# Products with the values in fp32, and one copy of the turned probabilities, in three self attentions

**Profiler page.** The page is one execution under the profiler, slowest core; times in us unless marked ns, Lnnn a source line. Parts: engine busy times, 40 slices in busy tenths (PEclk is TensorE's granted clock), DMA queues, the critical chain, the costliest instruction groups (busy, mean ns, idle before and its releaser), DMA issues.

```text
span 271.7 us, 5532 instructions; the slowest of 8 cores (267.9 to 271.7 us)
## 1 busy us (share of the span) xinstructions
PE 237.6 (87%) x1929; PEld 192.4 (71%) x1929; DVE 177.6 (65%) x447; ACT 154.0 (57%) x430; POOL 29.8 (11%) x70
## 2 busy tenths in 40 slices
PE   1997999999999999974896997999878799899885
PEld 0765778769999999762673866888766566568664
DVE  2655589856889988668758984433563754689620
ACT  2291288825677787549634995426380191379622
POOL 0002200023001000012013540100100100100010
PEclk9998899869999999996759899899999997999999
DMA  6999999999399999999000000000000000000000
GB/s 149 244 217 267 301 281 263 316 308 276 88 321 298 295 308 317 307 315 324 17 2 1 2 2 0 0 2 1 0 2 0 0 4 0 0 2 4 1 2 17
DMA packets 23035, 35.70 MB, mean 131 GB/s; under 512 B 1960, under 2 KB 19568, under 8 KB 22384
## 3 DMA queue, kind: packets, MB, share of 16 engines
q1 hardware_dynamic: 22464, 34.82, 43.9%
q10 hardware_dynamic: 544, 0.52, 0.6%
HBM read 35.23 MB, written 0.11 MB: 130 GB/s over the span
## 4 chain that ended last, share of the span: by engine, by line
PE 56%; DVE 16%; issue 12%; ACT 8%; POOL 5%; DMA 2%; SPq 0%; POOLq 0%; DVEq 0%; ACTq 0%
PE ring L655 8%; PE attn_out L843 6%; PE ring L800 5%; PE ring L832 5%; ACT P L962 4%; PE turned L741 4%; PE turned L631 4%; PE ring L714 3%; PE attn_out L777 3%; PE ring L823 3%; PE attn_out L807 3%; PE ring L722 2%; DVE negm L1286 2%; DVE P_turned L1313 2%; PE ring L669 2%
## 5 line engine op out<-in xcount | busy, mean ns | idle before, releaser
L962 ACT ACTIVATE P<-ring,negm 112x112 f32<-112x112 f32 (+1 forms) x80 | 34.7, 448 | 20.5 <-DVE negm L1286 20.0
L741 PEld LDWEIGHTS turned<-ident,P 112*125 112x125 f32 (+1 forms) x208 | 28.6, 177 | 16.3 <-DVE P_turned L1313 6.9
L741 PE MATMUL turned<-ident,P 112*125 112x112 f32 (+1 forms) x208 | 36.2, 289 | 4.1 <-DVE P_turned L1313 2.9
L1286 DVE TENSOR_REDUCE negm<-ring 112x1 f32<-112x375 f32 (+1 forms) x44 | 24.3, 560 | 8.1 <-PE ring L722 5.3
L1313 DVE TENSOR_TENSOR P_turned<-turned,P_turned 125x336 f16<-125x336 f32 (+1 forms) x44 | 23.4, 531 | 4.6 <-ACT P_turned L983 4.1
L1067 POOL TENSOR_TENSOR nrm<-mv,neghalf 112x1 f32<-112x1 f32 x11 | 6.4, 580 | 172.9 <-DVE mv L1141 172.9
L983 ACT ACTIVATE P_turned<-turned 125x336 f16<-125x336 f32 (+1 forms) x44 | 20.8, 475 | 1.4 <-PE turned L741 1.3
L962 ACT ACTIVATE P<-ring,negm,dmul 112x112 f32<-112x112 f32 (+1 forms) x32 | 17.6, 563 | 6.9 <-POOL negm L1075 6.9
L714 PE MATMUL ring<-keys_context_plain,keys_self 128*112 128x375 f16 x96 | 20.0, 328 | 0.3 <-DVE keys_self L1232 0.2
L631 PE MATMUL turned<-causal,ident 112*112 112x448 bf16 x73 | 19.8, 398 | 0.0
L962 ACT ACTIVATION_READ_ACCUMULATOR P<-ring,negm 112x1 f32 x80 | 16.8, 209 | 0.0
(11 more groups left out here) (203 smaller groups left out, 538.3 us busy)
## 6 DMA issues: line engine op xcount, KB each, us to landing
late_w<-in_L_xattn_e_w_dram SPq DMA_DIRECT2D x12, 1024.0 KB, 13.7
ff_w<-in_L_xattn_e_w_dram SPq DMA_DIRECT2D x2, 1024.0 KB, 12.5
attn_w<-in_L_xattn_e_w_dram SPq DMA_DIRECT2D x2, 1024.0 KB, 11.1
late_w<-in_L_xattn_wkv_dram SPq DMA_DIRECT2D x1, 2048.0 KB, 13.6
ff_w<-in_L_xattn_ff_w_dram SPq DMA_DIRECT2D x1, 2048.0 KB, 14.1
rows<-in_rows_dram SPq DMA_DIRECT2D x1, 1680.0 KB, 18.0
ff_w<-in_L_xattn_ff_w_dram SPq DMA_DIRECT2D x1, 1024.0 KB, 17.5
attn_w<-in_L_xattn_wq_dram SPq DMA_DIRECT2D x1, 1024.0 KB, 15.6
```

The lines of the kernel that those rows point to most:

```text
L741: last = pe.transpose(TP[j % 2][0:w, i * T:(i + 1) * T], P[0:T, j % NP, i * w:(i + 1) * w], ident[0:T, 0:T])
L962: last = act.activation(P[0:T, j % NP, cs], frm[0:T, cs], ACT.Exp, bias=negm[:, j % 4, i:i + 1], scale=scale, accum_out=sums[:, parity(L), ...
L1286: dve.tensor_reduce(negm[:, j % 4, 0:L.per], src, AX.X, ALU.max, negate=True).then_inc(s["max_done"], 1)
```

**Starting point.**

| | before |
|---|---|
| time, median of 3 runs | 273.61 us (273.46 to 273.71) |
| profiled execution: its own time | 273.49 us |
| its span on the slowest core | 271.7 us |
| TensorE busy (matmul) | 237.6 us, 87% |
| VectorE busy | 177.6 us, 65% |
| ScalarE busy | 154.0 us, 57% |
| mean granted TensorE clock, the two dies | 0.952 and 0.943 |

**Task.**

```python
scores = jnp.einsum('bhqd,bhkd->bhqk', q, k) * scale
scores = jnp.where(causal_mask, scores, -jnp.inf)
w = jax.nn.softmax(scores, axis=-1)
out = jnp.einsum('bhqk,bhkd->bhqd', w, v)      # the products that change
x = x + out.transpose(0, 2, 1, 3).reshape(b, s, h * d) @ wo + bo
```

**Modification.** In the plain and the wide self attentions VectorE copies the turned probabilities out of PSUM once as fp32, and the values likewise. ScalarE has no part in either any more. The products with the values take both in fp32, one for each head. The 16-bit buffers are read as fp32 in place; an offset keeps the 16-bit parts of the other attentions in the same end of that buffer.

```diff
-        vS = values_self[0:T]
+        vS = values_self[0:T].rearrange("p a n -> p (a n)").bitcast(F32)
...
-        PTI = PT[:].bitcast(BF16)
+        PTI, PTF = PT[:].bitcast(BF16), PT[:].bitcast(F32)
...
+        def turned_at(L):
+            return 8 * T - (1 if L.quant else 2) * L.per * L.chunks * T
...
 TensorE, av:
+                            if not L.cross and not L.quant:
+                                last = pe.matmul(O[half][0:T, ho * L.hd:(ho + 1) * L.hd], PTF[0:T, j % NT, i * T:(i + 1) * T], vS[:, vs],
+                                                 start=True, stop=True)
+                                continue
                             terms = [(0, 0)] if L.quant else [(0, 0), (0, 1), (1, 0)]
...
 ScalarE:
-                    elif kind == "ve":
-                        wait_full(act, ("v", L.name))
-                        act.activation(vS[:, 0, 0:D], ring_bank(("v", L.name))[0:T, 0:D], ACT.Copy).then_inc(s["part_done"], 1)
...
-                    elif kind == "v2e":
-                        i, = a
-                        wait_full(act, ("v2", L.name, i))
-                        act.activation(vS[:, 0, i * D:(i + 1) * D], ring_bank(("v2", L.name, i))[0:T, 0:D], ACT.Copy
-                                       ).then_inc(s["part_done"], 1)
...
-                    elif kind == "te" and not L.quant:
+                    elif kind == "te" and not L.quant and L.cross:
...
 VectorE:
-                    elif kind in ("ve", "vce", "v2e"):
+                    elif kind in ("ve", "v2e"):
+                        ringkey, i = ({"ve": "v", "v2e": "v2"}[kind], L.name) + a, a[0] if a else 0
+                        wait_full(dve, ringkey)
+                        dve.tensor_copy(vS[:, i * D:(i + 1) * D], ring_bank(ringkey)[0:T, 0:D]).then_inc(ring_mark(ringkey), 1)
...
-                        if not L.quant:
+                        if not L.quant and not L.cross:
+                            dve.wait_ge(s["tp_done"], j + 1)
+                            if j >= NT:
+                                dve.wait_ge(s["av_done"], j - NT + 1)
+                            ins = dve.tensor_copy(PTF[0:T, j % NT, 0:w], src)
+                        elif not L.quant:
```

More of the change, by code:

```diff
@@ L291, in __init__ @@
         self.xb = self.order(lambda k, L: k == "xb")
-        self.part = self.order(lambda k, L: k == "v2e" or k in ("ve", "kce", "vce") and not L.quant or k == "q" and L.cross and not L.quant)
+        self.part = self.order(lambda k, L: k in ("kce", "vce") and not L.quant or k == "q" and L.cross and not L.quant)
         self.int = self.order(lambda k, L: k in ("q", "k", "ve", "kcq") and bool(L.quant))
@@ L308, in __init__ @@
                 self.scaled[st[1].name, st[2]] = {eng: counts[eng] for eng in by}
-        self.tp_act = self.order(lambda k, L: k == "te" and not L.quant)
+        self.tp_act = self.order(lambda k, L: k == "te" and not L.quant and L.cross)
         self.fin = self.order(lambda k, L: k == "fin")
@@ L771, in _ @@
                                     b = (lp * L.per + i) * L.chunks + c
-                                    p = (PTI if L.quant else PT)[0:L.chunk, j % NT, b * T:b * T + 128]
+                                    at = turned_at(L) + b * T
+                                    p = (PTI if L.quant else PT)[0:L.chunk, j % NT, at:at + 128]
                                     if L.quant:
@@ L775, in _ @@
                                     else:
-                                        v = vC[:, c, lv, vs] if L.cross else vS[:, lv, vs]
+                                        v = vC[:, c, lv, vs]
                                     last = pe.matmul(O[half][:, ho * L.hd:(ho + 1) * L.hd], p, v, start=c == 0 and ti == 0,
@@ L982, in _ @@
                             act.wait_ge(s["av_done"], j - NT + 1)
-                        act.activation(PT[0:L.chunk, j % NT, 0:w], TP[j % 2][0:L.chunk, 0:w], ACT.Copy).then_inc(s["tp_hi"], 1)
+                        at = turned_at(L)
+                        act.activation(PT[0:L.chunk, j % NT, at:at + w], TP[j % 2][0:L.chunk, 0:w], ACT.Copy).then_inc(s["tp_hi"], 1)
                     elif kind == "fg":
@@ L1252, in _ @@
                                                  ALU.add, ALU.mult).then_inc(ring_mark(key), 1)
-                    elif kind in ("ve", "vce", "v2e"):
-                        dve.wait_ge(s["part_done"], plan.part[key] + 1)
[L1256 to L1265, removed]
+                    elif kind in ("ve", "v2e"):
+                        ringkey, i = ({"ve": "v", "v2e": "v2"}[kind], L.name) + a, a[0] if a else 0
+                        wait_full(dve, ringkey)
+                        dve.tensor_copy(vS[:, i * D:(i + 1) * D], ring_bank(ringkey)[0:T, 0:D]).then_inc(ring_mark(ringkey), 1)
+                    elif kind == "vce":
+                        dve.wait_ge(s["part_done"], plan.part[key] + 1)
+                        ringkey = ("vc", L.name) + a
+                        dve.tensor_tensor(vC[:, a[0], 1, :], ring_bank(ringkey)[0:MC, 0:D], vC[:, a[0], 0, :], ALU.subtract
+                                          ).then_inc(ring_mark(ringkey), 1)
                     elif kind == "kce":
@@ L1309, in _ @@
                         src = TP[j % 2][0:L.chunk, 0:w]
-                        if not L.quant:
+                        if not L.quant and not L.cross:
[4 more added lines that the diff above has]
+                        elif not L.quant:
                             dve.wait_ge(s["tp_hi"], plan.tp_act[key] + 1)
-                            ins = dve.tensor_tensor(PT[0:L.chunk, j % NT, w:2 * w], src, PT[0:L.chunk, j % NT, 0:w], ALU.subtract)
+                            at = turned_at(L)
+                            ins = dve.tensor_tensor(PT[0:L.chunk, j % NT, at + w:at + 2 * w], src, PT[0:L.chunk, j % NT, at:at + w], ALU.subtract)
                         else:
@@ L1317, in _ @@
                                 dve.wait_ge(s["av_done"], j - NT + 1)
-                            ins = dve.tensor_scalar(PTI[0:L.chunk, j % NT, 0:w], src, MAGIC, 255.0, ALU.subtract, ALU.min)
+                            at = turned_at(L)
+                            ins = dve.tensor_scalar(PTI[0:L.chunk, j % NT, at:at + w], src, MAGIC, 255.0, ALU.subtract, ALU.min)
                         ins.then_inc(s["turned"], 1)
```

**Forecast.** TensorE, VectorE and ScalarE were taken to alternate in all three layers; 0.2 us saved in each plus 0.1 us for values gave 0.7 us, with products even: 272.9 us, range 272.0 to 273.9.

**Effect.** The kernel now needs 1.6% more time.

The kernel got slower: 278.32 us (median of 6 runs, 277.94 to 279.23) against 273.66 us for the kernel before beside it (273.21 to 274.54), a ratio of 1.0165 with a 95% interval of 1.0137 to 1.0194. The profiled execution took 277.94 us; its span on the slowest core is 276.0 us.

A forecast was written before the change was run, and what follows sets the result against it.

The forecast's parts named there:

- copies on the path: Three changed layers: moving ScalarE's copies to VectorE saves 0.2 us each, plus 0.1 us for values evicted within other layers: 0.7 us.
- products counted as even: TensorE, each group: twelve 16-bit products, 0.45 us with run-out, traded for four fp32 ones, at most about 0.44 us.
- the price of a product: TensorE: eight fp32 products of 112 columns take 0.88 us, 0.11 us each; with 16 or 64 columns perhaps less.
- The other side: Rival, TensorE: fp32 product about 0.2 us however narrow; two groups a layer lose 0.4 us each, 275.3 us; slower 0.12.
- most of the 9 us of copies taken from ScalarE run beside something that stays: Three layers: ScalarE loses twelve turned copies (0.54 us each) and six value copies (0.40 us); little of that ends a wait.
- a faster instruction: VectorE: a copy instead of a subtraction of the same 448 columns (0.57 to 0.61 us) saves perhaps 0.05 us.

**Why the prediction was wrong.**

**What was forecast.** 272.9 us, 0.7 us faster, from two terms: copies on the path worth 0.7 us, and products counted as even. Measured: 278.32 us, 4.66 us slower.

**The main cause.** The fp32 products made the kernel slower, through their weight loads. With a single copy and 16-bit products the three layers took 25.16, 21.94 and 18.49 us; with a single copy and fp32 products 26.86, 23.17 and 20.19 us. The difference is 1.70, 1.23 and 1.70 us, 4.63 us in all. With fp32 products whose weights have 16 columns instead of 112 (the outputs of the other queries left out), the kernel was back at 0.9971 (0.9933 to 1.0008) of the time before; from the first group of products to the end of the fourth the plain layers took no more than before, and the wide layer, with 64 columns of values, kept half of its loss (5.65 us, for 5.04 us before and 6.26 us after).

**The step that failed: the price of a product.** The prediction read a row of eight fp32 matmuls of 112 columns in 0.88 us as eight products of 0.11 us, so four as 0.44 us. An fp32 product is two records in the trace: 96 records for 48 products here, 64 for 32 in the feed-forward layer the row came from. The row is four products of 0.22 us, and the narrow ones cost nearly that, 0.72 us for four until TensorE's next work. The second error is in the same comparison: 0.45 us for the twelve 16-bit products was a duration with the run-out of the last, and until the next work they take 0.31 us. So "even" was 0.41 us a group to the worse.

**Why narrow products are not cheap.** A product with 16 columns of values is little but its weight load: the turned probabilities of one head, 112 columns. In 16 bits the kernel before loaded 128 columns, and such a load takes 96 ns; in fp32 it takes 178 ns for each of the two matmuls. When 16-bit products were made to load 112 columns, their load rose to 132 ns and twelve of them took 0.60 us instead of 0.31 us. The Trainium skill, page TensorE: Matmul & The Clock Gate, section Weight-path perf modes — Fast Weight Load (FWL) and DoubleRow, says that the fast load is on when there are 128 weights and the input is not FP32; the trace agrees, 96 ns for 128 columns and 132 ns for 112. The change thus gave up a fast load that the 16 spare columns had paid for.

**The other side was named, and its share of the path was too small.** The prediction's strongest rival was an fp32 product of about 0.2 us however narrow, because its weights take longer to load, with two groups of 0.4 us a layer on the path, 275.3 us. The 0.4 us was right: it is 0.41 us. The count was not: three of four groups are on the path in every layer. Counted on each core from the start of the layer's first group, the fourth one ended at 5.62 us in the first layer with 16-bit products and a single copy, and at 6.94 us with fp32 ones; in the wide layer at 5.04 and 6.26 us; and in the third, the last self attention, at 3.82 and 5.22 us (medians). That is 1.32, 1.22 and 1.40 us, 3.94 us in all, where nine groups at 0.41 us give 3.7 us. TensorE takes its work in order, so a longer group delays the next turn and with it the next copy; only the third group runs while VectorE is busier than TensorE. The other 0.7 us of the 4.63 lie mostly behind the last product of the plain layers: what follows there to the end of the layer took 2.04 us at full clock, and 2.5 to 2.9 us in the kernel after, where the granted clock had fallen on all eight cores in both layers. With 16-bit products and the single copy it had fallen on four of eight in either layer; in the kernel before on three in the first layer, but on seven in the last.

**What the copy was worth.** The prediction held that most of the 9 us of copies taken from ScalarE run beside something that stays, and that the copies bring 0.2 us for each layer. That little of the 9 us counts was right; the 0.7 us was a second step that failed. With the copy alone the time was 0.9977 (0.9945 to 1.0009) of the time before, not clear of no change. The layers got 0.36, 0.00 and 0.59 us shorter, but from the start of the first group to the end of the fourth they took 5.62, 5.04 and 3.82 us where the kernel before took 5.69, 5.04 and 3.84 us: 0.09 us less in all. The rest lies ahead of the first group in the first layer, which starts between 16.8 and 18.8 us on the cores of the kernel before, and behind the last product in the last layer, where the clock had fallen on fewer cores (2.24 us for 2.82 us). Whether the copy had a part in that clock is not shown. A copy by VectorE takes as long as the subtraction did (0.61 us), so nothing comes from a faster instruction. Two copies follow each other at once (1.10 us for two) where the second had waited for ScalarE, but that hardly moved the products.

**What stays open.** From the first group to the end of the fourth, the three layers took 3.85 us more in the kernel after than in the kernel before, of 4.66 us measured. The whole layers took 3.68 us more, since what lies ahead of the groups and behind them differs in both directions. About 1 us is in the cross attentions after the plain layers (0.49 and 0.73 us by the medians). In the first of them the cores of the kernel before themselves range from 29.59 to 31.78 us. In the last one a core loses some 0.75 us when its clock falls to the lower level for a while (about 29.7 us at a mean granted 0.91 to 0.94, about 29.0 us at 0.96 to 1.00), and this happened on five of eight cores after and on two before; with the copy alone it was five of eight too. So that part is not shown to come from the fp32 products, and no run was made to find out what it comes from. Why with fp32 products every core ends the plain layers at the lower clock was not tried either. The clock is no rival for the main cause, though: the groups became longer by the same amount on every core that held the full clock, and the first three groups of each layer ran at a granted 1.00 on at least seven of the eight cores in both kernels.

**What to carry to other kernels.**

Count products, not records, before pricing a matmul from a row, and compare durations up to the engine's next work on both sides. Where the moving side is narrow, a matmul costs its weight load: look at the load's type and number of columns first, and see whether a padded 16-bit operand already gets a fast one. Three 16-bit products can cost less than half of one fp32 product, and fewer instructions on TensorE are then no gain.

**What the runs showed of the hardware that was not expected.**

**A load of more columns can be shorter.** 16-bit weights of 128 columns loaded in 96 ns, of 112 columns in 132 ns; fp32 weights of 112 columns in 178 ns, of 16 columns in 93 ns.

**The pace of narrow products follows these loads in the main.** In groups with 16 columns of values, a 16-bit product with 128 columns of weights came every 26 ns (0.31 us for 12) and with 112 columns every 50 ns (0.60 us for 12); an fp32 matmul came every 90 ns with 112 columns (0.72 us for 8) and every 38 ns with 16 (0.30 us for 8). The Trainium skill, page TensorE: Matmul & The Clock Gate, section LDWEIGHTS (loading the stationary operand), states a load time of columns / 1.2 ns; worked out for 112 columns that is 93 ns, an estimate. It is close to the fp32 pace here, but the 16-bit pace with as many columns, 50 ns, was about half of it, and there the measurement decides; at a granted clock of 0.50 that pace was 93 ns too (1.12 us for 12).

**At the lower clock a group of products takes twice as long, but not with the short load.** On the slowest core of the kernel after, the granted clock fell in the last self attention, behind groups of fp32 products with short gaps between them. Its stretches (us, busy time of each engine with its instructions, granted clock, DMA share, GB/s):

```profile
224.00:227.00 3.00, 2.73 (x27) 2.44 (x26) 0.86 (x2) 1.24 (x8) 0.00 (x0) 1.00 0.03 5
227.00:231.00 4.00, 3.86 (x22) 3.40 (x20) 1.76 (x5) 0.00 (x0) 0.00 (x0) 0.56 0.00 0
```

Over the last two groups alone (227.90 to 230.90) the granted clock was 0.50, the 1.2 GHz level. They took 3.00 us until the next work, 1.5 us each, where a group of eight takes 0.72 to 0.81 us at full clock, and the longest load is 307 ns for 178 ns. This core needed 21.92 us for the layer, the other seven about 20.2 us. The kernel before had such stretches in the same layer (0.61 from 226 to 230 us on its slowest core, behind the last group). On core 6 its last group fell into one:

```profile
225.89 0.48 PE L777 MATMUL attn_out<-values_self,P_turned 112*128 112x16 f16 x12 [0.38 <-DVE P_turned L1313]
226.23 1.17 PE L800 MATMUL ring<-late_w,OT 128*112 128x256 f32 x2
```

```profile
225.89:226.23 0.34, 0.34 (x12) 0.34 (x13) 0.00 (x0) 0.00 (x0) 0.00 (x0) 0.50 0.00 0
```

The twelve 16-bit products with 128 columns of weights took 0.34 us there at a granted 0.50, for 0.31 us at full clock.
